# A mixture-of-experts kernel whose GpSimd loop turn begins with the next gather and scatters a tile that is one older

## The chip, the cores and the metric

The kernel runs on one core of a Trainium2 chip. The metric is the device time of one execution in microseconds (us), the median of several runs. The kernel before takes 2233.87 us (three runs, 2231.21 to 2238.36).

## The reference

The reference is one adaLN/FFN block over 4096 tokens (16 batches of 256) of 512 features, in float32. Cut to what matters:

```python
H = x @ W.T + lora(x, A[itok], B[itok], scalings[itok])        # 4096 x 512
scores = softmax(H @ gate_w.T)                                 # 64 experts
topk_w, topk_idx = top_k(scores, 6)                            # 6 experts a token
buf[e, pos] = H[token]                                         # capacity 768 rows an expert
eo = (silu(buf @ w_gate.T) * (buf @ w_up.T)) @ w_down.T        # 352 hidden features
y[token] += eo[e, pos] * weight                                # scatter-add back to the tokens
return x + y + shared_swiglu(H)
```

## The kernel before, in words

**First stage** (about the first 615 us). The kernel makes H, writes it to DRAM as `H_rows`, routes every token, writes each token's number and weight into its slot of `slot_token` (192 indirect DMAs of GpSimd), and adds the shared expert and the residual into the output `out_dram`. Slots that no token takes keep what the padding load put there: the number of one of 128 spare rows behind the 4096 tokens, with the weight 0. SyncE writes zeros into these spare rows of `H_rows` and `out_dram` at the start.

**Second stage** (from about 615 us to the end). The experts' rows are worked off in tiles of 128 slots; here there are 223 tiles for 64 experts, 2 to 5 tiles an expert. A table in DRAM and SBUF (`tab`) says for each tile which column of the index array `idxT` and of the weight array `wT` it has, and the number of the first tile of its expert (`first`). For tile g:

- GpSimd gathers the 128 rows of H into `xg` by an indirect DMA (`gather`, L901 to L911). It first copies the tile's index column into `idxc` (L907), since the DMA reads its indices there.
- TensorE transposes `xg` into `xt_ps` (L1068); ScalarE and VectorE split it into a high and a low part (`xgh` L969, `xgl` L1010); TensorE multiplies it with the gate and up weights into `g_ps` and `u_ps` (L107 to L109); ScalarE's silu (`gs` L986) and VectorE's product (`hm` L1035) follow; TensorE transposes `hm` (`ht_ps` L1095), ScalarE and VectorE split it (`hh` L991, `hl` L1042 and L1043), and TensorE multiplies it with the down weights into `o_ps`.
- VectorE scales `o_ps` by the routing weights into `eo` (`weigh`, L1024; two halves, used in turn). GpSimd adds `eo` to the output rows with an accumulating indirect DMA (`add_rows`, the scatter, L937), after it has copied the index column into `idxd` (L930).

TensorE's order in a turn is fixed: gate and up of tile g, transposes of the rows of tile g + 1, down of tile g - 1, transposes of the hidden part of tile g. VectorE's order is `hm` of g, `xgl` of g + 1, `weigh` of g - 1, `hl` of g, then the low parts `wl` of 2 to 4 pieces of the next expert's weights (L1030). ScalarE makes the high parts `wh` (L982). SyncE loads the experts' weights `w_raw` (L103), four loads of 544 KB an expert, each behind the landing of the one before; the first of the four waits until `wl` of an earlier expert has set the buffer free (`wl_ready`).

What sets the order around the change is written out by hand with semaphores. GpSimd's loop turn is `gather(g + 3)`, then `add_rows(g)`. `gather` waits until the rows' buffer has been transposed (`tx_done`), copies the indices, waits for that copy (`idx_ready`), and issues the DMA; `hold` (L62 to L65) puts a semaphore increment between the waits and the DMA. `add_rows` waits for the scatter of two tiles before, for all scatters of earlier experts (they may add to the same tokens) and for `eo_ready`. `weigh` waits for the scatter that read the same half of `eo` two tiles before. Before the loop there are two scatters of zeros (`add_nothing`, L912 to L923), which start the counts; the first three `weigh` wait for both of them.

Of the kernel before, what the change touches and what calls it, by code (L numbers as in the profile page):

```python
# [4 lines left out]
P = 128  # L5
TOK, D = 4096, 512
BATCH, SEQ = 16, 256
KD = D // P
E, TOPK = 64, 6
# [6 lines left out]
CT = CAP // P  # L16
# [12 lines left out]
C_ID, C_TRI, C_ONE, C_IOTA, C_G, C_TG, C_M, C_AD, C_P = 0, 128, 256, 384, 448, 960, 964, 972, 973  # L29
# [8 lines left out]
def moe_kernel(nc, xT, xn, WT, AT, BT, scal, idx, gwT, cst, pad, shg, shd, wE, out):  # L38
    f32, f32r, bf16, i32, u32 = (mybir.dt.float32, mybir.dt.float32r, mybir.dt.bfloat16,
                                 mybir.dt.int32, mybir.dt.uint32)  # L40
    ALU, ACT, AX = mybir.AluOpType, mybir.ActivationFunctionType, mybir.AxisListType

    H_d = nc.dram_tensor("H_rows", (TOK + P, D), f32).ap()
    HT_d = nc.dram_tensor("H_cols", (NG, P, KD, GRP), f32).ap()
# [3 lines left out]
    top = ExitStack()  # L50
    with top:
        def sb(ctx, name, shape, dt=f32):
            return ctx.enter_context(nc.sbuf_tensor(name, shape, dt))
# [27 lines left out]
        idxT = sb(top, "idxT", [P, NCOL], i32)  # L81
# [8 lines left out]
        xg = sb(top, "xg", [P, D])  # L90
        idxc = sb(top, "idxc", [P, 1], i32)
        w_loaded, wh_ready, wl_ready = sem("w_loaded"), sem("wh_ready"), sem("wl_ready")
# [19 lines left out]
        with ExitStack() as ctx:  # L112
# [150 lines left out]
            with nc.Block() as block:  # L263
                @block.sync
                def _(sp):
# [8 lines left out]
                    sp.dma_start(xraw[1][:], xT[1]).then_inc(x_loaded, 16)  # L274

                    for n in range(NCOL // P):
                        sp.dma_start(slot_d[n * P * P:(n + 1) * P * P, :].rearrange("(q p) a -> q (p a)", p=P),
                                     pad).then_inc(slot_padded, 16)
                    sp.wait_ge(zero_ready, 1)
                    for rows in (H_d, out):  # L280
                        sp.dma_start(rows[TOK:TOK + P, :], zero[:]).then_inc(pad_stored, 16)

# [28 lines left out]
                    def residual(j, par):  # L311
                        sp.dma_start(xres[par], x_rows[j]).then_inc(x_res, 16)

                    residual(0, 0)

                    def group(n, first, last):
# [22 lines left out]

                    group(0, True, False)  # L340

                    sp.wait_ge(tab_ready, 1)
# [13 lines left out]
                    sp.wait_ge(tab_loaded, 16)  # L356
                    sp.wait_ge(pad_stored, 32)

                @block.gpsimd
                def _(pool):  # L360
# [40 lines left out]
                    with pool.Fori(1, BATCH // 2) as i:  # L401
                        for par in range(2):
                            scatter(2 * i + par, par, i)

                    pool.wait_ge(h_stored, 16 * BATCH)
                    pool.wait_ge(pad_stored, 32)
                    pool.wait_ge(idxT_ready, 1)
                    pool.tensor_copy(idxc[:], idxT[:, 0:1]).then_inc(idx_ready, 1)
                    pool.wait_ge(idx_ready, 1)
                    hold(pool, "pool")  # L410
                    pool.indirect_dma_start(out=xg[:], out_offset=None, in_=H_d,
                                            in_offset=bass.IndirectOffsetOnAxis(ap=idxc[:], axis=0)).then_inc(xg_loaded, 16)

# [86 lines left out]
                def _(dve):  # L500
# [188 lines left out]
                    def tile_table():  # L689
# [21 lines left out]
                        tb.next(dve.tensor_scalar(nobody[:], T_, 0.0, None, ALU.is_equal))  # L711
                        tb.next(dve.tensor_tensor(qf[4][:], nobody[:], c[:, C_TG:C_TG + 4], ALU.mult))
                        tb.next(dve.tensor_tensor(qf[4][:], qf[4][:], G_, ALU.add))
                        tb.next(dve.scalar_tensor_tensor(qf[3][:], nobody[:], float(2 * NCOL), qf[3][:], ALU.mult, ALU.add))
# [136 lines left out]
        with ExitStack() as ctx:  # L851
# [25 lines left out]
            with nc.Block() as block:  # L877
# [14 lines left out]
                def _(pool):  # L892
# [5 lines left out]
                    def place_word(g):  # L898
                        word = pool.snap(field(pool, g, T_COL, 0, (1 << 18) - 1))
                        return word & 511, word >> 9  # L900

                    def gather(g):
                        col, _ = place_word(g)

                        pool.wait_ge(xg_loaded, 16 * g)
                        pool.wait_ge(tx_done, g)
                        pool.tensor_copy(idxc[:], idxT[:, bass.ds(col, 1)]).then_inc(idx_ready, 1)  # L907
                        pool.wait_ge(idx_ready, g + 1)
                        hold(pool, "pool")
                        pool.indirect_dma_start(out=xg[:], out_offset=None, in_=H_d,  # L910
                                                in_offset=bass.IndirectOffsetOnAxis(ap=idxc[:], axis=0)).then_inc(xg_loaded, 16)  # L911

# [28 lines left out]
                    pairs = pool.snap(all_but_three(pool) >> 1)  # L941
                    for g in range(1, 3):
                        gather(g)

# [3 lines left out]
                    with pool.Fori(0, pairs) as i:  # L948
                        for par in range(2):
                            gather(2 * i + par + 3)  # L950
                            add_rows(2 * i + par, par, i)

                    rest = pool.snap(pairs * 2)
                    for n in range(4):
                        if n < 2:
                            gather(rest + 3 + n)
                        add_rows(rest + n, n % 2, pairs + n // 2)
# [217 lines left out]
```

## Time and profile before

| what | value |
|---|---|
| median of 3 runs | 2233.87 us (2231.21 to 2238.36) |
| the profiled execution's own time | 2243.63 us |
| its span, first to last instruction | 2241.7 us |
| TensorE (PE) busy | 2126.8 us, 95% |
| VectorE (DVE) busy | 1191.0 us, 53% |
| ScalarE (ACT) busy | 813.3 us, 36% |
| GpSimd (POOL) busy | 1100.9 us, 49% |
| granted TensorE clock, mean | 0.985 of full speed |

The span is divided by engine. A row of a timeline says when an instruction began, how long it took, and in brackets how long its engine had sat idle before it and what ended that. An indirect DMA of GpSimd has two lengths: the time in which GpSimd makes it (in the timeline) and the time until its data have landed (in the chain of waits and in the landing line).

### The profile page before, as it was taken

The numbers are of one execution on the slowest core, as the hardware profiler recorded it, in microseconds if no ns is written. First come the engines' busy times: TensorE is split into PE (matmuls) and PEld (weight loads), VectorE is DVE, ScalarE is ACT, GpSimd is POOL, SyncE is SP. The second block draws the span as 40 slices with busy tenths as digits, with TensorE's granted clock in tenths as the row PEclk, the third lists the DMA queues.
The fourth block names the chain that finished last, engine by engine and source line by source line (L and its number), as shares of the span: only waits on it lengthen the run. The fifth ranks groups of instructions, "written<-read, shape, count | busy, mean of one in ns | idle before, by whom it ended". The sixth has DMA issues, their size and how long they took to land.

```text
span 2241.7 us, 49964 instructions
## 1 busy us (share of the span) xinstructions
PE 2126.8 (95%) x11667; PEld 1874.4 (84%) x11668; DVE 1191.0 (53%) x2328; ACT 813.3 (36%) x1701; POOL 1100.9 (49%) x1152
## 2 busy tenths in 40 slices
PE   7999999999989999999999999999999999999996
PEld 5787777777788888888888898888888889888886
DVE  7888522232345555555555555555555555555553
ACT  3343121121234434344443343344344444443442
POOL 5777770000045555554555555455555555555554
PEclk8999999999999999999999999999999999999998
DMA  6344221112466766667666666666666766666754
GB/s 235 119 124 137 58 81 56 56 56 75 134 149 156 172 147 165 163 158 176 165 155 152 169 152 151 155 162 164 155 165 174 174 166 163 169 161 166 177 130 70
DMA packets 122679, 320.01 MB, mean 143 GB/s; under 512 B 20513, under 2 KB 29473, under 8 KB 121442
## 3 DMA queue, kind: packets, MB, share of 16 engines
q1 hardware_dynamic: 64962, 196.82, 28.9%
q0 software_dynamic: 57696, 122.92, 27.9%
q8 instruction: 11, 0.18, 0.0%
q14 instruction: 10, 0.08, 0.0%
HBM read 234.54 MB, written 85.66 MB: 143 GB/s over the span
## 4 chain that ended last, share of the span: by engine, by line
PE 47%; DMA 18%; issue 4%; POOL 1%; POOLq 1%; DVE 0%; DVEq 0%; ACT 0%
DMA xg<-H_rows,idxc 13%; PE o_ps L107 5%; PE o_ps L108 5%; PE o_ps L109 5%; PE xt_ps L1068 5%; PE g_ps L107 5%; PE u_ps L107 4%; PE u_ps L109 4%; PE g_ps L108 4%; PE g_ps L109 4%; PE u_ps L108 4%; DMA out_dram<-eo,idxd 4%; PE ht_ps L1095 2%; POOL idxc L907 1%; POOLq L869 1%
## 5 line engine op out<-in xcount | busy, mean ns | idle before, releaser
L937 POOL DMA_INDIRECT out_dram<-eo,idxd x224 | 531.1, 2371 | 473.4 <-DVE eo L1024 228.0
L1024 DVE TENSOR_SCALAR eo<-o_ps,wT 128x512 f32 (+1 forms) x223 | 167.4, 751 | 413.4 <-DMA out_dram<-eo,idxd 213.9
L1030 DVE TENSOR_TENSOR wl<-w_raw,wh x512 | 343.2, 713 | 2.3 <-ACT wh L982 1.9
L910 POOL DMA_INDIRECT xg<-H_rows,idxc x224 | 231.3, 1033 | 195.6 <-POOL idxc L907 195.6
L107 PE MATMUL g_ps<-wh,xgh 128*128 128x352 f32 x892 | 310.5, 348 | 8.6 <-issue 6.8
L982 ACT CAST wh<-w_raw x512 | 302.6, 645 | 4.6 <-DMA w_raw<-wE_dram 2.4
L109 PE MATMUL u_ps<-wh,xgl 128*128 128x352 f32 x892 | 290.7, 326 | 0.0
L107 PE MATMUL u_ps<-wh,xgh 128*128 128x352 f32 x892 | 289.6, 325 | 0.0
L109 PE MATMUL g_ps<-wh,xgl 128*128 128x352 f32 x892 | 289.3, 324 | 0.0
L108 PE MATMUL g_ps<-wl,xgh 128*128 128x352 f32 x892 | 288.7, 324 | 0.0
L108 PE MATMUL u_ps<-wl,xgh 128*128 128x352 f32 x892 | 287.5, 322 | 0.0
L107 PE MATMUL o_ps<-wh,hh 128*128 128x512 f32 (+1 forms) x669 | 285.8, 427 | 1.8 <-DVE hl L1043 1.8
L986 ACT ACTIVATE gs<-g_ps 128x352 f32<-128x352 f32 x223 | 103.6, 465 | 459.9 <-PE u_ps L109 459.9
L108 PE MATMUL o_ps<-wl,hh 128*128 128x512 f32 (+1 forms) x669 | 266.4, 398 | 0.0
L109 PE MATMUL o_ps<-wh,hl 128*128 128x512 f32 (+1 forms) x669 | 265.4, 397 | 0.0
L1035 DVE TENSOR_TENSOR hm<-gs,u_ps 128x352 f32<-128x352 f32 x223 | 116.2, 521 | 229.5 <-ACT gs L986 228.9
L394 POOL DMA_INDIRECT slot_token<-pair_now,scI_now x192 | 204.3, 1064 | 67.8 <-issue 54.9
L991 ACT CAST hh<-ht_ps 128x256 fp32r<-128x256 f32 x223 | 83.4, 374 | 414.6 <-PE ht_ps L1095 414.6
L1010 DVE TENSOR_TENSOR xgl<-xt_ps,xgh 128x512 fp32r<-128x512 f32 x223 | 154.2, 691 | 85.6 <-ACT xgh L969 79.3
L1068 PE MATMUL xt_ps<-ident,xg 128*128 128x128 f32 x896 | 139.5, 279 | 63.1 <-DMA xg<-H_rows,idxc 60.0
L107 PEld LDWEIGHTS g_ps<-wh,xgh 128*128 128x128 f32 x892 | 168.3, 189 | 14.7 <-issue 13.9
L1068 PEld LDWEIGHTS xt_ps<-ident,xg 128*128 128x128 f32 x896 | 106.4, 141 | 86.2 <-DMA xg<-H_rows,idxc 79.4
(210 smaller groups left out, 3886.2 us busy)
## 6 DMA issues: line engine op xcount, KB each, us to landing
w_raw<-wE_dram SPq DMA_DIRECT2D x256, 544.0 KB, 4.4
xraw<-xT_dram SPq DMA_DIRECT2D x16, 512.0 KB
H_rows<-H_s SPq DMA_DIRECT2D x16, 512.0 KB
H_cols<-HT_s SPq DMA_DIRECT2D x16, 512.0 KB, 4.1
wt_raw<-H_cols SPq DMA_DIRECT2D x8, 1024.0 KB, 5.5
xraw<-xn_dram SPq DMA_DIRECT2D x32, 256.0 KB
out_dram<-xraw SPq DMA_DIRECT2D x32, 256.0 KB, 2.0
out_dram<-eo,idxd POOLq DMA_INDIRECT x226, 6.0
```

The costliest lines, as they stand in the source:

```text
L107: nc.tensor.matmul(out_, lh, rh, start=first, stop=False)
L108: nc.tensor.matmul(out_, lh, rl, start=False, stop=False)
L109: return nc.tensor.matmul(out_, ll, rh, start=False, stop=last)
L394: pool.indirect_dma_start(out=slot_d, out_offset=bass.IndirectOffsetOnAxis(ap=scI_now[par][:, n:n + 1], axis=0), in_=pair_now[par][:, i, k ...
L910: pool.indirect_dma_start(out=xg[:], out_offset=None, in_=H_d, in_offset=bass.IndirectOffsetOnAxis(ap=idxc[:], axis=0)).then_inc(xg_loaded ...
L937: pool.indirect_dma_start(out=out, out_offset=bass.IndirectOffsetOnAxis(ap=idxd[par][:], axis=0), in_=eo[:, par * D:(par + 1) * D], in_off ...
L982: act.copy(wh16[:, q % (2 * NCH), :], raw16[:, q % (2 * NCH), :]).then_inc(wh_ready, 1)
L1010: dve.tensor_tensor(xgl[:], xt_ps[:], xgh[:], ALU.subtract).then_inc(xgl_ready, 1)
L1024: dve.tensor_scalar(eo[:, bass.ds((g & 1) * D, D)], o_ps[:], wT[:, bass.ds(col, 1)], None, ALU.mult).then_inc(eo_ready, 1)
L1030: dve.tensor_tensor(wl16[:, q % (2 * NCH), :], raw16[:, q % (2 * NCH), :], wh16[:, q % (2 * NCH), :], ALU.subtract).then_inc(wl_ready, 1)
L1035: dve.tensor_tensor(hm[:], gs[:], u_ps[:, 0:F], ALU.mult).then_inc(hm_ready, 1)
L1068: last = nc.tensor.transpose(xt_ps[:, k * P:(k + 1) * P], xg[:, k * P:(k + 1) * P], ident[:])
```

## The change

1. There are two index buffers `idxc`. The index copy is taken out of `gather` and becomes `take_index(g, par)`, which runs one gather ahead. `gather` now only waits for the copy made earlier and for `tx_done`, and issues the DMA. The wait on the landing of the gather before is dropped.
2. Three gathers instead of two stand ahead of the two `add_nothing`. The loop turn is `gather(g + 4)`, `take_index(g + 5)`, `add_rows(g)`: the scatter is that of a tile one older than before.
3. The padding rows double (`H_rows` and the output have 256 spare rows). The slots of columns 384 and up, which no expert owns, get the second 128; `add_nothing` and the tile behind the last one use that part.
4. In the tile table, a tile that belongs to no expert now has `first` = 0 in place of its own number; one VectorE instruction goes.
5. SyncE's two stores of zeros at the start become four, and stand behind the batches' loop, after the first residual load; the wait for them follows the first group.

```diff
-        idxc = sb(top, "idxc", [P, 1], i32)
+        idxc = [sb(top, f"idxc{p}", [P, 1], i32) for p in range(2)]
...
                     for n in range(NCOL // P):
                         sp.dma_start(slot_d[n * P * P:(n + 1) * P * P, :].rearrange("(q p) a -> q (p a)", p=P),
-                                     pad).then_inc(slot_padded, 16)
-                    sp.wait_ge(zero_ready, 1)
-                    for rows in (H_d, out):
-                        sp.dma_start(rows[TOK:TOK + P, :], zero[:]).then_inc(pad_stored, 16)
+                                     pad[n * P >= E * CT]).then_inc(slot_padded, 16)
...
                     residual(0, 0)
+                    sp.wait_ge(zero_ready, 1)
+                    for rows in (H_d, out):
+                        for n in range(2):
+                            sp.dma_start(rows[TOK + n * P:TOK + (n + 1) * P, :], zero[:]).then_inc(pad_stored, 16)
...
-                        tb.next(dve.tensor_tensor(qf[4][:], nobody[:], c[:, C_TG:C_TG + 4], ALU.mult))
-                        tb.next(dve.tensor_tensor(qf[4][:], qf[4][:], G_, ALU.add))
+                        tb.next(dve.tensor_copy(qf[4][:], G_))
...
-                    def gather(g):
+                    def take_index(g, par):
                         col, _ = place_word(g)
-                        pool.wait_ge(xg_loaded, 16 * g)
+                        pool.tensor_copy(idxc[par][:], idxT[:, bass.ds(col, 1)]).then_inc(idx_ready, 1)
+                    def gather(g, par):
+                        pool.wait_ge(idx_ready, g + 1)
                         pool.wait_ge(tx_done, g)
-                        pool.tensor_copy(idxc[:], idxT[:, bass.ds(col, 1)]).then_inc(idx_ready, 1)
-                        pool.wait_ge(idx_ready, g + 1)
                         hold(pool, "pool")
                         pool.indirect_dma_start(out=xg[:], out_offset=None, in_=H_d,
-                                                in_offset=bass.IndirectOffsetOnAxis(ap=idxc[:], axis=0)).then_inc(xg_loaded, 16)
+                                                in_offset=bass.IndirectOffsetOnAxis(ap=idxc[par][:], axis=0)).then_inc(xg_loaded, 16)
...
-                    for g in range(1, 3):
-                        gather(g)
+                    take_index(1, 1)
+                    for g in range(1, 4):
+                        gather(g, g % 2)
+                        take_index(g + 1, 1 - g % 2)
...
                     with pool.Fori(0, pairs) as i:
                         for par in range(2):
-                            gather(2 * i + par + 3)
+                            gather(2 * i + par + 4, par)
+                            take_index(2 * i + par + 5, 1 - par)
                             add_rows(2 * i + par, par, i)
                     rest = pool.snap(pairs * 2)
+                    gather(rest + 4, 0)
                     for n in range(4):
-                        if n < 2:
-                            gather(rest + 3 + n)
                         add_rows(rest + n, n % 2, pairs + n // 2)
```

```order
L907 REGISTER_ALU [waits tx_done,xg_loaded]
L907 ISA
L907 COPY idxc<-idxT 128x1
L908 REGISTER_ALU
L910 DMA xg<-H_rows,idxc 128x512 [waits idx_ready]
L869 ISA
L869 TENSOR_LOAD tab
```

GpSimd, the first half of a loop turn, with the change, up to the scatter.

```order
L914 DMA xg<-H_rows,idxc 128x512 [waits tx_done]
L870 ISA
L870 TENSOR_LOAD tab
L870 ISA x2
L907 REGISTER_ALU
L907 ISA
L907 COPY idxc<-idxT 128x1
L870 ISA
L870 TENSOR_LOAD tab
L870 ISA x2
```

The index copy has moved behind the gather that it stood ahead of, and the scatter's way now has two table reads and two copies behind the gather's DMA, where it had one of each.

GpSimd, ahead of the loop, with the change; before, the two scatters of zeros stood behind the second gather and had no table read or index copy between.

```order
L914 DMA xg<-H_rows,idxc 128x512 [waits idx_ready,tx_done]
L870 TENSOR_LOAD tab
L870 ISA x2
L907 REGISTER_ALU
L907 ISA
L907 COPY idxc<-idxT 128x1
L919 COPY idxd<-idxT 128x1 [waits y_stored]
L925 DMA out_dram<-eo,idxd 4352x512 [waits idxd_ready,eo_zeroed]
L919 COPY idxd<-idxT 128x1
L925 DMA out_dram<-eo,idxd 4352x512 [waits added0,idxd_ready,eo_zeroed]
```

The gather in the first row is the third, where it was the second, and so the scatters of zeros stand one tile later.

## Rows read from the trace of the kernel before

**Rows 1.** The page: the span and TensorE's busy time (busy us, share, instructions).

```profile
span 2241.7 us, 49964 instructions
PE 2126.8 (95%) x11667; PEld 1874.4 (84%) x11668; DVE 1191.0 (53%) x2328; ACT 813.3 (36%) x1701; POOL 1100.9 (49%) x1152
```

**Rows 2.** Waits of TensorE from 645 to 2218 us: total us, times, longest.

```profile
PE xt_ps L1068 <- DMA xg<-H_rows,idxc: 57.1, 54, 2.4
```

**Rows 3.** Windows: busy us by engine (instructions), granted clock, DMA share, GB/s.

```profile
640.40:2217.94 1577.54, 1513.31 (x8800) 1385.94 (x8801) 870.07 (x1609) 643.13 (x1385) 839.62 (x881) 0.99 0.67 159
1215.97:1224.35 8.38, 8.38 (x40) 7.60 (x41) 3.40 (x6) 2.31 (x5) 3.42 (x4) 0.80 0.53 125
```

**Rows 4.** Timeline of two turns: start us, us, instruction, count [idle before, what ended it].

```profile
1200.43 0.60 PE L1068 MATMUL xt_ps<-ident,xg 128*128 128x128 f32 x4
...
1204.55 0.75 DVE L1024 TENSOR_SCALAR eo<-o_ps,wT 128x512 f32 x1 [2.17 <-issue]
...
1205.54 0.28 DVE L1043 TENSOR_TENSOR hl<-ht_ps,hh 96x128 fp32r<-96x128 f32 x1
...
1205.74 1.35 DVE L1030 TENSOR_TENSOR wl<-w_raw,wh  x2
...
1206.12 2.44 POOL L937 DMA_INDIRECT out_dram<-eo,idxd  x1 [1.77 <-DMA out_dram<-eo,idxd]
...
1207.19 0.60 PE L1068 MATMUL xt_ps<-ident,xg 128*128 128x128 f32 x4
...
1209.65 1.03 POOL L910 DMA_INDIRECT xg<-H_rows,idxc  x1 [0.87 <-POOL idxc L907]
...
1215.97 0.66 PE L1068 MATMUL xt_ps<-ident,xg 128*128 128x128 f32 x4 [1.86 <-DMA xg<-H_rows,idxc]
```

**Rows 5.** Chain of waits, same stretch: start us, us, what.

```profile
1209.65 6.28 DMA xg<-H_rows,idxc
```

**Rows 6.** Timeline of SyncE, 1209 to 1211 us: one of the four weight loads.

```profile
1209.93 0.33 SPq L103 DMA_DIRECT2D w_raw<-wE_dram  x1
```

**Rows 7.** Timeline of a turn in which GpSimd was free at the transposes' end.

```profile
1238.07 0.60 PE L1068 MATMUL xt_ps<-ident,xg 128*128 128x128 f32 x4
...
1238.97 0.20 POOL L907 COPY idxc<-idxT 128x1 int32 x1
...
1240.05 1.03 POOL L910 DMA_INDIRECT xg<-H_rows,idxc  x1 [0.87 <-POOL idxc L907]
...
1241.22 0.18 POOL L930 COPY idxd<-idxT 128x1 int32 x1
```

**Rows 8.** Tile eo, 645 to 2218 us: the scatters' time from issue to landing.

```profile
DMA to landing us min/median/max: 4.7/6.0/8.6
```

**Rows 9.** Timeline of GpSimd, first stage: indirect DMAs beside VectorE's work.

```profile
261.25 2.62 POOL L394 DMA_INDIRECT slot_token<-pair_now,scI_now  x1 [0.30 <-issue]
...
304.42 0.98 POOL L394 DMA_INDIRECT slot_token<-pair_now,scI_now  x1 [0.30 <-issue]
```

**Rows 10.** Timeline of VectorE over the same two: operations with both inputs in SBUF.

```profile
260.73 2.28 DVE L593 TENSOR_TENSOR wtl<-wt_raw,wth 128x2048 fp32r<-128x2048 f32 x1
...
304.71 0.69 DVE L631 TENSOR_TENSOR sml<-HT_s,smh 128x512 fp32r<-128x512 f32 x1 [0.69 <-ACT smh L485]
```

**Rows 11.** Timeline of the second stage's start: the scatters of zeros and what waits.

```profile
626.16 0.98 POOL L910 DMA_INDIRECT xg<-H_rows,idxc  x1 [0.82 <-POOL idxc L907]
...
628.23 1.63 POOL L921 DMA_INDIRECT out_dram<-eo,idxd  x1 [0.90 <-POOL idxd L915]
...
631.53 0.66 PE L1068 MATMUL xt_ps<-ident,xg 128*128 128x128 f32 x4 [1.02 <-DMA xg<-H_rows,idxc]
...
634.06 1.59 POOL L921 DMA_INDIRECT out_dram<-eo,idxd  x1 [4.01 <-issue]
...
639.14 0.75 DVE L1024 TENSOR_SCALAR eo<-o_ps,wT 128x512 f32<-128x512 f32 x1 [5.61 <-DMA out_dram<-eo,idxd]
...
640.40 1.01 PE L1068 MATMUL xt_ps<-ident,xg 128*128 128x128 f32 x4 [1.90 <-DMA xg<-H_rows,idxc]
```

**Rows 12.** Timeline of GpSimd at the end: the last scatters.

```profile
2222.90 1.61 POOL L937 DMA_INDIRECT out_dram<-eo,idxd  x1 [1.24 <-DMA out_dram<-eo,idxd]
...
2232.92 1.57 POOL L937 DMA_INDIRECT out_dram<-eo,idxd  x1 [3.92 <-DMA out_dram<-eo,idxd]
```

More of the change, by code:

```diff
@@ L41, in moe_kernel @@
     ALU, ACT, AX = mybir.AluOpType, mybir.ActivationFunctionType, mybir.AxisListType
-    H_d = nc.dram_tensor("H_rows", (TOK + P, D), f32).ap()
+    H_d = nc.dram_tensor("H_rows", (TOK + 2 * P, D), f32).ap()
     HT_d = nc.dram_tensor("H_cols", (NG, P, KD, GRP), f32).ap()
@@ L340, in _ @@
                     group(0, True, False)
+                    sp.wait_ge(pad_stored, 64)
                     sp.wait_ge(tab_ready, 1)
@@ L356, in _ @@
                     sp.wait_ge(tab_loaded, 16)
-                    sp.wait_ge(pad_stored, 32)
                 @block.gpsimd
@@ L405, in _ @@
                     pool.wait_ge(h_stored, 16 * BATCH)
-                    pool.wait_ge(pad_stored, 32)
+                    pool.wait_ge(pad_stored, 64)
                     pool.wait_ge(idxT_ready, 1)
-                    pool.tensor_copy(idxc[:], idxT[:, 0:1]).then_inc(idx_ready, 1)
+                    pool.tensor_copy(idxc[0][:], idxT[:, 0:1]).then_inc(idx_ready, 1)
                     pool.wait_ge(idx_ready, 1)
@@ L411, in _ @@
                     pool.indirect_dma_start(out=xg[:], out_offset=None, in_=H_d,
-                                            in_offset=bass.IndirectOffsetOnAxis(ap=idxc[:], axis=0)).then_inc(xg_loaded, 16)
+                                            in_offset=bass.IndirectOffsetOnAxis(ap=idxc[0][:], axis=0)).then_inc(xg_loaded, 16)
                 @block.scalar
@@ L900, in place_word @@
                         return word & 511, word >> 9
-                    def gather(g):
+                    def take_index(g, par):
                         col, _ = place_word(g)
-                        pool.wait_ge(xg_loaded, 16 * g)
+                        pool.tensor_copy(idxc[par][:], idxT[:, bass.ds(col, 1)]).then_inc(idx_ready, 1)
+                    def gather(g, par):
+                        pool.wait_ge(idx_ready, g + 1)
                         pool.wait_ge(tx_done, g)
-                        pool.tensor_copy(idxc[:], idxT[:, bass.ds(col, 1)]).then_inc(idx_ready, 1)
-                        pool.wait_ge(idx_ready, g + 1)
                         hold(pool, "pool")
                         pool.indirect_dma_start(out=xg[:], out_offset=None, in_=H_d,
-                                                in_offset=bass.IndirectOffsetOnAxis(ap=idxc[:], axis=0)).then_inc(xg_loaded, 16)
+                                                in_offset=bass.IndirectOffsetOnAxis(ap=idxc[par][:], axis=0)).then_inc(xg_loaded, 16)
                     def add_nothing(par):
@@ L1161 @@
         "cst": cst,
-        "pad": np.broadcast_to(np.stack([np.arange(TOK, TOK + P), np.zeros(P)], 1).astype(np.float32).reshape(1, 2 * P), (P, 2 * P)),
+        "pad": np.stack([np.broadcast_to(np.stack([np.arange(TOK, TOK + P) + n * P, np.zeros(P)], 1).astype(np.float32)
+                                         .reshape(1, 2 * P), (P, 2 * P)) for n in range(2)]),
         "shg": chunks(np.concatenate([L0_ffn_sh_gate[:FS5], L0_ffn_sh_up[:FS5], L0_ffn_sh_gate[FS5:], L0_ffn_sh_up[FS5:]], 0)).reshape(P, -1),
@@ L1169 @@
     args = [nc.dram_tensor(k, v.shape, mybir.dt.from_np(v.dtype), kind="ExternalInput").ap() for k, v in arrays.items()]
-    out = nc.dram_tensor("out_dram", (TOK + P, D), mybir.dt.float32, kind="ExternalOutput").ap()
+    out = nc.dram_tensor("out_dram", (TOK + 2 * P, D), mybir.dt.float32, kind="ExternalOutput").ap()
     moe_kernel(nc, *args, out)
```

## The prediction

> **What bounds the kernel now.** The first view is the page's list of engines: TensorE is busy for 2126.8 of 2241.7 us [rows 1], so a change of GpSimd's order can win only what TensorE spends waiting, and can lose whatever new waits reach it. The second is the list of TensorE's waits from 645 to 2218 us: the one large entry is the row transposes waiting for the gather, 57.1 us over 54 times, the longest 2.4 [rows 2]. A turn without a stall takes 1207.19 − 1200.43 = 6.76 us [rows 4]; the stretch of the 220 regular turns, 1577.54 us long [rows 3], gives 7.17 a turn. A wait can cost more than itself: the turn from 1215.97 to 1224.35 behind a wait of 1.86 [rows 4] took 8.38 with a granted clock of 0.80 [rows 3], some 1.7 above 6.76.
>
> Why the rows come late is read from the timeline. Times below are counted from the end of a tile's row transposes, which sets the buffer free. With GpSimd free, the transposes end at 1238.67, the index copy runs at 1238.97 and the gather at 1240.05 [rows 7]: 1.38. With GpSimd still inside a scatter (1206.12 + 2.44 = 1208.56), the transposes of 1207.79 are answered by a gather at 1209.65 [rows 4]: 1.86. That gather was 6.28 us under way [rows 5], with a weight load issued at 1209.93 beside it [rows 6], and so landed at 1215.93, to be used at 1215.97. The next transposes could have begun 6.76 − 0.60 = 6.16 after the last ones ended, so an offset of 1.4 to 1.9 and a flight of over 4.7 make a wait.
>
> **Term 1, the gather's offset.** The index copy with its round trip leaves the way between the transposes and the gather. What stays is semaphore, sequencer work and issue. The rows have it as 0.87 from the end of an index copy to its gather [rows 4, 7], and as 0.82 from the end of `eo` (1204.55 + 0.75) to its scatter at 1206.12 [rows 4]. I take 0.85 to 0.9, against 1.38 or more now, so about 0.5 earlier. Each of the 54 waits shrinks by that: 54 × 0.5 = −27. Ends: 0, if the rows meet the loads as before, and −57, the whole of it.
>
> **Term 2, the clock.** Of waits like the one of 1.86, with its 1.7 lost, I count on four being shortened below the point where the turn behind suffers: −7. Ends 0 and −9.
>
> **Term 3, the scatter.** Behind the gather, GpSimd now reads the table and copies an index for the next gather, and then does the same for the scatter. Today the scatter's copy starts 1.17 after the gather (1241.22 − 1240.05) [rows 7]. A second read with copy is at most as long, and I take 1.0. Behind the last copy the issue takes about 0.35 of register work and 0.82. With the gather at 0.87 and its copy, that puts the scatter at about 4.5 (4.35 to 4.9); today one of two tiles on starts at 1206.12 − 1201.03 = 5.1 [rows 4]. But it now belongs to a tile one turn older. Landing takes 6.0 in the median and 8.6 at most [rows 8], so it lands at 10.5 or later, while the `weigh` that wants the same half of `eo` could begin one turn on at 6.76 + 1204.55 − 1201.03 = 10.3 [rows 4]. What was an ample reserve becomes about none.
>
> How long the scatter occupies GpSimd depends on where it meets VectorE's `wl`, which starts at 1205.74, or 4.71 [rows 4]. Begun inside `wl`, the scatter took 2.44 [rows 4], against 1.61 with nothing beside it [rows 12]. The first stage has the same twice. An indirect DMA begun at 261.25, inside `wtl` (260.73 to 263.01), took 2.62; one begun at 304.42, just ahead of `sml` at 304.71, took 0.98, and `sml` its usual 0.69 [rows 9, 10]. At 4.5 the scatter is ahead of `wl` and takes 1.6, so I expect the short form in most turns.
>
> The price then lies with the first tile of each expert (62 in these turns), whose scatter waits for the landing of the one before. Its end on GpSimd is 4.5 + landing + 0.87 + 1.6: with 6.0 that is 13.0, ahead of the next transposes' end at 13.5, with the middle of the upper half (7.3) 14.3, with 8.6 it is 15.6. So half of them, 31, delay the next gather, by 0.8 at the middle; I take half of that as reaching TensorE, since only 54 of 220 gathers are waited for today: 31 × 0.4 = +12. Ends: 0 (all land by the median) and 31 × 1.1 = +35 (all at the maximum, half of 2.1).
>
> **Term 4, the start.** Now two gathers stand ahead of the scatters of zeros, which are issued at 628.23 and 634.06; the first `weigh` waits for both until 639.14, and the transposes of 640.40 run after that [rows 11]. The first of them follows the gather of 626.16 by 2.07 [rows 11]. With the third gather ahead, it must follow the transposes that end at 632.2: 632.6 or so for the gather, 635.7 for the first with the extra copies, 641.5 for the second and 646.6 for `weigh`, 7.5 later. Of that TensorE feels 7, as one turn of other work cannot be drawn forward. Ends +4 and +9.
>
> **Term 5, the rest.** The end gets one more scatter, with 1.61 and 1.57 for those there and issued behind each other's landing from 2222.90 to 2232.92 [rows 12]. The last real tile's scatter still waits for its own `eo`, and the added one can lie before it: 0, within ±1.5. SyncE's stores of zeros move behind a residual load in the first stage, the pad's second value and the VectorE instruction that goes lie there too; the first scatter that needs the zeros comes after 600 us. All these are hidden at zero, and would cost a microsecond or two if their cover went.
>
> Sum: −27 − 7 + 12 + 7 = −15. The profiled execution has a span of 2241.7 and a time of 2243.63, which is 9.8 above the median of 2233.87. Against its own time the sum gives 2228.6; against the median, 2219.
>
> **The rivals.** First, **slower: the scatter falls inside `wl`.** It decides at 4.71: if the two reads and copies take 0.25 longer than I put them, the scatter begins after `wl` has, and is held to its end. Then it takes 2.4 to 3.1 and lands at 4.75 + 0.8 to 1.5 + 6.0, thus 11.5 or later, beyond the 10.3 of `weigh`. `hl` stands behind `weigh` on VectorE, and TensorE's next down products wait for `hl`. GpSimd also holds the next gather back. I keep −10 of term 1 and −7 of term 2, take the bad end of term 3, +35, and the start's +7: +25, so 2259. For it speaks that the reserve is only 0.2 us, and that my sum of steps is from rows of another order; against it, that the sum takes each read and copy in full, one behind the other.
>
> Second, **the whole of the waiting goes.** If loads no longer fall beside the gathers, then all 57 and the clock's 8.5 go, with +6 for late scatters and +7 for the start: −52, so 2182. Against it: a flight of 6.28 with a gather at 0.87 still lands at 7.15, a microsecond past 6.16, so loads and gathers would have to part; for it, that a load's time is set by `wl`, which this change may shift against the gathers.
>
> Third, **the gathers gain nothing.** A load is issued when `wl` of an earlier expert has ended, and `wl` stands in TensorE's turn as the gather does. If TensorE's turns shrink, the loads come earlier with them, and the flights that meet one stretch by what the gather was moved. Then 0 + 0 + 12 + 7 = +19: 2253. The row for it is the 6.28 [rows 5] with the load 0.28 behind the gather [rows 6].
>
> Fourth, **a blocked `wl`.** A scatter begun ahead of `wl` could hold VectorE as well as be held by it. From 4.71 to 4.5 + 1.6 = 6.1 is 1.4. VectorE has some of this to spare; taking a third as lost in one turn of each expert is 62 × 0.45 = 28 more, while the short scatters make term 3 nearly 0: −27 − 7 + 28 + 7 = about 0, so 2235. The `sml` of 0.69 [rows 10] beside the DMA of 304.42 [rows 9] speaks against it. (The Trainium skill, SBUF — State Buffer, section "SBUF: two separate sides", has this as a rule: the port pair that VectorE and GpSimd share is an exclusive lock, held for a whole instruction by whichever starts first, while the other fully blocks. By that rule the DMA of 261.25 being held agrees, the `sml` that ran on does not, and the time would be the 2235 of this rival.)
>
> **How the numbers follow.** Forecast 0.45 (own range −35 to −2), slower 0.22, the whole wait gone 0.14, no gain 0.12, blocked `wl` 0.07. The predicted time is the forecast's 2219. The range, 2188 to 2258, takes in the forecast with the ends of its terms, the third and fourth rivals, about half of the first, and part of the second, and leaves out 0.2. A measurement here tells about 0.3% from no change, 6.7 us. Faster by more than that: most of the forecast, all of the second, some 0.52 after the forecast's upper end is taken off. Slower: most of the first and third, 0.32. The fourth and the forecast's upper end make 0.16 within.
>
> **What would show it.** In the changed kernel's trace the gather should begin 0.85 to 0.9 after the transposes, TensorE's wait for rows fall to about 30 us, and the scatter begin about 4.5 and take 1.6. The start's `weigh` should come at about 646.6. The first rival would show scatters of 2.4 to 3.1, `eo` waiting for landings and TensorE waiting for `hl`; the third, flights longer by half a microsecond; the fourth, `wl` of over 0.8 a piece. The forecast fails if the scatter's start is off by 0.25, or if loads and gathers meet otherwise than now.

## The result, and the profile after

The changed kernel takes 2168.73 us (2166.08 to 2170.35, four runs) against 2236.11 (2231.21 to 2239.64) for the kernel before beside it: 67 us less, a ratio of 0.968 with a 95% interval of 0.9657 to 0.9704. Its profiled execution took 2167.37, with a span of 2165.3.

The page's list of engines of the changed kernel:

```profile
span 2165.3 us, 49628 instructions
...
PE 2102.9 (97%) x11667; PEld 1863.3 (86%) x11668; DVE 1189.2 (55%) x2327; ACT 811.6 (37%) x1701; POOL 925.4 (43%) x1152
```

The window that answers to the first of [rows 3], in the same columns, and TensorE's waits over the regular turns, which answer to [rows 2]:

```profile
638.53:2142.29 1503.76, 1489.94 (x8802) 1374.91 (x8800) 869.72 (x1611) 642.04 (x1386) 664.28 (x881) 1.00 0.70 167
```

```profile
PE xt_ps L1074 <- DMA xg<-H_rows,idxc: 4.6, 8, 1.0
PE g_ps L107 <- issue: 0.8, 1, 0.8
```

The 220 turns take 73.8 us less. (The two profiled executions, of 2243.63 and 2167.37, lie 76.3 apart, the medians 67.) TensorE's idle time in them (the window's length less its busy time) goes from 64.2 to 13.8, and 8.4 of what stays is one wait at the start. The waits for gathered rows fell from 57.1 us in 54 to 4.6 in 8. The same number of matmuls is busy 23.4 us less. Part of that is waiting too: ahead of a wait the last matmul is drawn with its whole length of 0.32, where matmuls begin 0.16 apart, so 46 waits fewer are 46 × 0.16 = 7 us. Another 7 is in the 24 gate and up matmuls of a turn, of which the down products take 3 back (last section). And 7 are the clock, read from windows in the same columns, the first before, the second changed:

```profile
1036.50:1039.90 3.40, 3.19 (x10) 2.70 (x11) 0.69 (x1) 0.59 (x1) 0.89 (x2) 0.50 0.88 118
651.60:2142.29 1490.69, 1485.28 (x8788) 1371.43 (x8787) 866.15 (x1604) 641.02 (x1384) 658.93 (x876) 1.00 0.70 168
```

In the kernel before, four waits for rows (2.39, 1.86, 2.24 and 2.33) were each followed by 3.4 us at a granted clock of 0.50, which is 1.2 GHz; a fifth, of 2.17, was not. At half speed 3.4 us cost 1.7, and four of them 7. The changed kernel's clock is 1.00 from 651.60 to the end of its turns. Some 5 us are not assigned.

GpSimd is busy 175 us less with the same 1152 instructions. The timeline of one turn of the changed kernel shows where:

```profile
871.51 0.60 PE L1074 MATMUL xt_ps<-ident,xg 128*128 128x128 f32 x4
...
872.98 1.02 POOL L914 DMA_INDIRECT xg<-H_rows,idxc  x1 [2.17 <-issue]
...
874.00 0.20 POOL L907 COPY idxc<-idxT 128x1 int32 x1
...
874.43 0.18 POOL L934 COPY idxd<-idxT 128x1 int32 x1 [0.23 <-issue]
...
874.94 0.75 DVE L1030 TENSOR_SCALAR eo<-o_ps,wT 128x512 f32 x1 [1.49 <-PE o_ps L109]
...
875.82 1.60 POOL L941 DMA_INDIRECT out_dram<-eo,idxd  x1 [1.20 <-DVE eo L1030]
...
876.14 1.34 DVE L1036 TENSOR_TENSOR wl<-w_raw,wh  x2
```

Counted from the transposes' end (872.11), the gather starts at 0.87, as forecast. The scatter starts at 3.71, not 4.5, and takes 1.60, since it begins 0.32 ahead of `wl`. The bracket names `eo`, but this scatter adds an older tile; what it follows is its index copy, whose end lies 1.21 ahead of it. `weigh` begins at 2.83 and `wl` at 4.03, where 3.52 and 4.71 were read [rows 4]. The tile `eo` over the same turns, to be set beside [rows 8]:

```profile
L941 POOL DMA_INDIRECT out_dram<-eo,idxd x219: 1603/1604/2205, 660.1 to 2141.2; - x110
...
DMA to landing us min/median/max: 4.6/4.9/6.7
```

The median scatter takes 1.60, and lands after 4.9 in place of 6.0. The start answers to [rows 11]:

```profile
633.20 0.97 POOL L914 DMA_INDIRECT xg<-H_rows,idxc  x1 [5.17 <-PE xt_ps L1074]
...
635.39 1.61 POOL L925 DMA_INDIRECT out_dram<-eo,idxd  x1 [0.91 <-POOL idxd L919]
...
641.01 1.58 POOL L925 DMA_INDIRECT out_dram<-eo,idxd  x1 [3.81 <-DMA out_dram<-eo,idxd]
...
646.12 0.75 DVE L1030 TENSOR_SCALAR eo<-o_ps,wT 128x512 f32<-128x512 f32 x1 [12.37 <-DMA out_dram<-eo,idxd]
...
647.54 0.77 PE L107 MATMUL o_ps<-wh,hh 128*128 128x512 f32 x1 [8.41 <-DVE hl L1049]
```

`weigh` comes at 646.12 (forecast 646.6), and TensorE waits 8.4 for what is behind it on VectorE.

### The profile page after: what moved, and what is told of

Read it like the earlier page. It is cut to its first block, busy times and chain, and to the rows that moved or that the text cites. A ratio compares the mean times of both kernels' runs of the same rounds, so it can differ in the third digit from the quotient of the medians.

```text
span 2165.3 us, 49628 instructions
## 1 busy us (share of the span) xinstructions
PE 2102.9 (97%) x11667; PEld 1863.3 (86%) x11668; DVE 1189.2 (55%) x2327; ACT 811.6 (37%) x1701; POOL 925.4 (43%) x1152
## 4 chain that ended last, share of the span: by engine, by line
PE 66%; DMA 4%; issue 1%; POOLq 0%; POOL 0%; DVE 0%; ACT 0%; DVEq 0%
PE o_ps L107 7%; PE o_ps L109 7%; PE o_ps L108 7%; PE g_ps L107 7%; PE g_ps L109 6%; PE u_ps L109 6%; PE u_ps L108 6%; PE g_ps L108 6%; PE u_ps L107 6%; PE xt_ps L1074 5%; PE ht_ps L1101 3%; DMA xg<-H_rows,idxc 3%; DMA out_dram<-eo,idxd 1%; POOLq L870 0%; POOL out_dram L941 0%
## 5 line engine op out<-in xcount | busy, mean ns | idle before, releaser
L941 POOL DMA_INDIRECT out_dram<-eo,idxd x224 | 361.2, 1613 | 281.8 <-DVE eo L1030 186.1
L108 PEld LDWEIGHTS g_ps<-wl,xgh 128*128 128x128 f32 x892 | 168.9, 189 | 0.0
L109 PEld LDWEIGHTS g_ps<-wh,xgl 128*128 128x128 f32 x892 | 168.4, 189 | 0.0
L107 PEld LDWEIGHTS u_ps<-wh,xgh 128*128 128x128 f32 x892 | 168.2, 189 | 0.0
```

Source lines behind the costliest of these rows:

```text
L107: nc.tensor.matmul(out_, lh, rh, start=first, stop=False)
L108: nc.tensor.matmul(out_, lh, rl, start=False, stop=False)
L109: return nc.tensor.matmul(out_, ll, rh, start=False, stop=last)
L941: pool.indirect_dma_start(out=out, out_offset=bass.IndirectOffsetOnAxis(ap=idxd[par][:], axis=0), in_=eo[:, par * D:(par + 1) * D], in_off ...
```

## The experiments

Each ratio is to the kernel before, run beside it.

**The copy alone.** The kernel before with two index buffers:

```diff
...
                     with pool.Fori(0, pairs) as i:
                         for par in range(2):
-                            gather(2 * i + par + 3)
+                            gather(2 * i + par + 3, 1 - par)
+                            take_index(2 * i + par + 4, par)
                             add_rows(2 * i + par, par, i)
...
```

> The kernel before with two index buffers and the index copy one gather ahead; the scatter stays that of the newer tile. Theory S (half of the gain is the gather's earlier start, the other half the scatter that starts ahead of wl, is short and lands earlier, so that the next gather is not behind it): the gather starts 0.88 after the transposes, the scatter still starts behind eo and inside wl and takes 2.4, flights stay at a mean of 4.3, TensorE's wait for rows falls from 57 to 20 to 30 us: about 2203 us, ratio 0.985. Rival O (the gather's earlier start is all): the waits go to about 5 and the time to 2160 to 2165, ratio 0.967, as the later start of the changed kernel is not in it.

Measured: 2215.93 us, 0.991 (0.9883 to 0.9938). In the trace the waits are

```profile
PE xt_ps L1076 <- DMA xg<-H_rows,idxc: 31.3, 43, 2.5
```

The gather starts at 0.89 in the median, and the scatter still takes 2.4. The rival is out. Theory S had the waits nearly right and the time 13 us too low: the flights did not stay at 4.3, they grew to 4.7 (table below).

**The older tile, with the copy back ahead of the gather.**

```diff
-                        pool.wait_ge(idx_ready, g + 1)
                         pool.wait_ge(tx_done, g)
+                        take_index(g, par)
+                        pool.wait_ge(idx_ready, g + 1)
...
```

> The changed kernel with the index copy back in front of the gather. Theory S: gather offset 1.38; the scatter, without a second copy ahead of it, starts about 3.9 to 4.2 after the transposes, close to the start of wl at 4.0. If it is ahead of wl, it takes 1.6, flights have a mean of 4.05 as in the changed kernel, waits are 15 to 25 us: 2195 to 2200 us, ratio 0.98. If it falls inside wl, it takes 2.4 and the time is 2230 to 2240. Rival O: with the old offset the waits are the old 50 to 57, and the start costs 7: 2240, ratio 1.00, and the scatters are short.

Measured: 2246.59 us, 1.0036 (1.0011 to 1.0062). The edit also moved the table read behind the wait, so the gather came at 1.96, and with that its waits were 57.8 us. So the run does not price the copy; it does show that a gather 0.6 later than in the kernel before brings the old waits back even with the older tile. It was repeated with the gather of the kernel before, word for word:

```diff
...
-                    take_index(1, 1)
                     for g in range(1, 4):
-                        gather(g, g % 2)
-                        take_index(g + 1, 1 - g % 2)
+                        gather(g)
...
-                            gather(2 * i + par + 4, par)
-                            take_index(2 * i + par + 5, 1 - par)
+                            gather(2 * i + par + 4)
                             add_rows(2 * i + par, par, i)
...
```

> The changed kernel with the kernel before's gather (table read ahead of the wait, index copy behind it); the run older_alone had the table read behind the wait too, which put its gather at 1.95. Theory S (scatter ahead of wl, short, lands early, so gathers fly shorter): gather offset 1.38, scatter at offset plus 2.5 = 3.9 after the transposes, just ahead of wl at 4.0, 1.6 long; flights 4.0 in the mean; waits for rows 15 to 25; with the start's +7 about 2200 us, ratio 0.98 to 0.985. Rival: at 3.9 the margin of 0.1 to wl does not hold, scatters take 2 or more, wl and weigh are late, 2235 to 2250.

Measured: 2175.78 us, 0.971 (0.9665 to 0.9755). Scatters and waits:

```profile
L938 POOL DMA_INDIRECT out_dram<-eo,idxd x219: 1603/1604/2251, 661.6 to 2147.7; - x110
```

```profile
PE xt_ps L1068 <- DMA xg<-H_rows,idxc: 6.7, 15, 1.5
```

With a gather as late as ever (1.36) the older tile's scatter alone brings all but 7 us of the gain, the later start included. This is more than theory S gave it.

**The scatter later.** The changed kernel with one, then two, idle reads of the table ahead of the scatter's own (shown with one):

```diff
                             take_index(2 * i + par + 5, 1 - par)
+                            place_word(2 * i + par)
                             add_rows(2 * i + par, par, i)
```

> The changed kernel with one more read of the table on GpSimd ahead of the scatter's own (the run late_scatter had two). The scatter's start moves from 3.71 to some 4.3 to 4.5 after the transposes, past the start of wl at 4.02. If the start against wl is the point that decides (theory S): the scatters take over 1.6 in many turns, land about 1 us later, flights lengthen towards 4.5, waits of 10 to 25 us come back: 2180 to 2215. If the loss of late_scatter (2265) came only from its weigh and hl being late (scatter at 5.4), a scatter at 4.4 with landing at 9.4 is still ahead of weigh and the time stays at 2165 to 2175.

> The changed kernel with two more reads of the table on GpSimd ahead of the scatter's own (nothing left out). The scatter starts about 1.0 later, at 4.7 after the transposes, inside wl (4.0 to 5.4). Theory S: it takes 2.4, lands at 10 or later, gathers beside a load fly 5.5 to 6 again, the waits for rows go from 5 back to 20 to 30 us: 2190 to 2197 us, ratio to the changed kernel 1.01 to 1.013 (0.98 to before). Rival O: the gather still starts 0.88 after the transposes, so the waits and the time stay within 5 us of the changed kernel's 2169.

Measured: 2229.79 us, 0.9945 (0.9921 to 0.9969), with one read; 2265.24, 1.0118 (1.0087 to 1.015), with two. A turn with one read:

```profile
1299.81 0.60 PE L1075 MATMUL xt_ps<-ident,xg 128*128 128x128 f32 x4
...
1304.80 1.35 DVE L1037 TENSOR_TENSOR wl<-w_raw,wh  x2
...
1304.91 2.72 POOL L941 DMA_INDIRECT out_dram<-eo,idxd  x1 [1.21 <-DVE eo L1031]
...
1311.30 0.75 DVE L1031 TENSOR_SCALAR eo<-o_ps,wT 128x512 f32 x1 [2.82 <-DMA out_dram<-eo,idxd]
```

The scatter at 4.50 begins 0.11 behind `wl` and takes 2.72; the next `weigh` waits for a landing and begins 4.17 after its own transposes (1307.13) in place of 2.83. TensorE's waits:

```profile
PE xt_ps L1075 <- DMA xg<-H_rows,idxc: 28.8, 41, 2.0
PE o_ps L107 <- DVE hl L1050: 7.4, 16, 0.7
```

So 0.8 us of delay on GpSimd costs 61 us, and 1.6 cost 97, with gathers at 0.89 in the median all the time. With one read, 91 of 219 scatters take over 1.9, where the changed kernel has 1: the edge is the start of `wl`, as theory S had it. With two reads the median scatter starts at 5.36, often behind `wl`'s pieces, and takes 1.6 again; there the late landing adds its own harm, and TensorE's waits for `hl` are 21.0 us in 45. Both losses were larger than theory S gave.

**`wl` behind the scatter.** The kernel before, GpSimd's order untouched, with idle reads of the table on VectorE between `hl` and `wl`, five at first, then two as shown; the same on the copy-alone kernel:

```diff
                         if not last:
+                            for _ in range(2):
+                                field(dve, g, T_COL, 0, (1 << 18) - 1)
                             split_weights(word)
```

> The kernel before with five more reads of the table on VectorE between hl and wl, so that wl starts at about 5.3 to 5.6 after the transposes in place of 4.4, and the scatter at 4.9 is ahead of it though nothing of GpSimd's order is changed. If the hold of the scatter by wl is what makes it land late and the gathers fly long: scatters of 1.6, landing about 1 us earlier, waits for rows 57 down to 25 to 35, 2200 to 2215. If the hold does no harm and only the scatter's earlier start helps: 2230 to 2245. If wl itself becomes late for hm: slower than 2245, with waits of TensorE for hm or wl.

> The run copy_alone (2216) with the same five reads of VectorE between hl and wl: the index copy is ahead, the scatter is the newer tile's, but short. If the hold by wl is the main harm, the scatter lands at 9.9, 2.3 after the next gather instead of 2.9, waits fall from 31 to 10 to 15, and the time to 2185 to 2195. If only the start of the scatter matters, it stays at 2210 to 2220.

With five reads, 2410.97 and 2411.59 us: `wl` fell into the next turn and made `hm` late. TensorE's waits in the first:

```profile
PE ht_ps L1097 <- DVE hm L1035: 87.4, 157, 1.7
...
PE xt_ps L1070 <- DMA xg<-H_rows,idxc: 8.0, 14, 1.0
```

All scatters took 1.6 there and the waits for rows were down to 8.0, but in turns of 7.66 us in the median, so the times tell nothing of the hold. With two reads:

> As late_wl on the kernel before, with two reads in place of five (the five put off wl into the next turn and made hm late, 2411 us): wl starts about 1.0 later, at 5.4 after the transposes, and its three pieces end at about 7.5, where hm wants to start. If the hold of the scatter by wl is what makes gathers fly long: scatters at 4.9 are 1.6 long, land about 1 us earlier, waits for rows fall from 57 to 15 to 30, 2195 to 2215, as long as hm is not late. If the hold does no harm: 2230 to 2245 with waits of 45 or more.

> As copy_late_wl, with two reads: the index copy ahead, the scatter the newer tile's at 4.9 but short. If the hold is the main harm, waits fall from 31 to under 12 and the time from 2216 to 2180 to 2195; if only the scatter's earlier start matters, 2210 to 2220.

Measured: 2190.15 us, 0.9784 (0.9745 to 0.9824), and 2186.79, 0.9764 (0.9718 to 0.9809). A turn of the first, and its waits:

```profile
1201.29 1.60 POOL L937 DMA_INDIRECT out_dram<-eo,idxd  x1 [2.08 <-DVE eo L1024]
...
1201.61 1.44 DVE L1030 TENSOR_TENSOR wl<-w_raw,wh  x2 [0.63 <-issue]
```

```profile
PE xt_ps L1070 <- DMA xg<-H_rows,idxc: 14.9, 23, 1.6
```

Idle work on VectorE makes the kernel before some 50 us faster, because the scatter now starts ahead of `wl`. The reads put the weight loads later too, but no fewer of the loads' packets begin during a gather's flight (97 in the mean against 88). So the hold of the scatter by `wl` was the larger harm, not the tile: 51 us against the 63 of the older tile, whose scatter is also free of the hold. With it gone, the earlier index copy is worth nothing that can be told here (2187 against 2190).

**What a wait needs beside the scatter.** The kernel before with small loads, which leave out fifteen sixteenths of the weights from the third expert on:

```diff
-                sp.dma_start(w_raw[:, a:a + LD], wE[e, :, n * LD:(n + 1) * LD]).then_inc(w_loaded, 16)
+                m = LD if isinstance(e, int) else LD // 16
+                sp.dma_start(w_raw[:, a:a + m], wE[e, :, n * LD:n * LD + m]).then_inc(w_loaded, 16)
```

> The kernel before with the weight loads of experts 2 and up cut to a sixteenth of their columns: all later experts are computed with mostly stale weights. Both theories need a load beside a gather for a wait, so flights should be 3.5 to 3.7, the waits for rows (57 us) go to under 3, and the time falls by 57 plus what lies behind the waits (the slowed clock, the first products of an expert): 2160 to 2172. If the scatter alone holds the gathers, waits of 20 or more stay: 2190 or above.

Measured: 2173.29 us, 0.9693 (0.9648 to 0.9738). The scatters were as long as before, and the waits gone:

```profile
L938 POOL DMA_INDIRECT out_dram<-eo,idxd x218: 1604/2437/3713, 657.2 to 2142.2; - x109
```

```profile
PE xt_ps L1069 <- DMA xg<-H_rows,idxc: 0.3, 1, 0.3
```

Loads as they were, scatters cut, on the copy-alone kernel:

```diff
-                        pool.indirect_dma_start(out=out, out_offset=bass.IndirectOffsetOnAxis(ap=idxd[par][:], axis=0),
-                                                in_=eo[:, par * D:(par + 1) * D], in_offset=None,
+                        pool.indirect_dma_start(out=out, out_offset=bass.IndirectOffsetOnAxis(ap=idxd[par][0:16], axis=0),
+                                                in_=eo[0:16, par * D:(par + 1) * D], in_offset=None,
```

> The run copy_alone with scatters of 16 rows in place of 128: seven eighths of every tile's additions to the output are left out. Theory S: the gather's rows wait behind the scatter's in GpSimd's queue; with a scatter that lands early the flights fall from a mean of 4.7 to about 4.0, without a load to 3.4, TensorE's wait for rows from 31 to under 8, and the time from 2216 to 2150 to 2165. Rival (the loads alone lengthen the flights, the scatter only follows them): flights stay at 4.5 to 4.7, waits at 25 to 31, 2205 to 2215.

Measured: 2164.03 us, 0.9657 (0.9612 to 0.9701), with waits of 5.9 us in 3. Nearly as many gathers as in the copy-alone run met a load's start (37 against 44, counted as in the table below), but these flew 4.34 in place of 5.66, and the others 3.58 in place of 4.43. Loads became faster too without the scatters' bytes (3.8 from issue to landing in place of 4.6). In the mean, flights are 3.6 with late scatters and small loads, 3.7 with small scatters and full loads, and 4.3 to 4.7 with both: a wait needs both.

**The parts held to be free, and the start.** First the kernel before with points 3 to 5 of the change.

> The kernel before with points 3 to 5 of the change alone (the doubled padding rows, first = 0 for tiles that belong to no expert, SyncE's stores of zeros moved). All theories: no difference, 2230 to 2242, ratio 0.997 to 1.003. A clear gain or loss here would be a part of the change that I held to be free.

Measured: 2237.65 us, 0.9998 (0.9971 to 1.0025): no difference. Its trace has waits for rows of 48.5 us in 51, where that of the kernel before, in a slower execution, has 57.1; so one trace gives the waits of this kernel to some 9 us. Then the changed kernel with its scatters of zeros set apart:

```diff
                         gather(g, g % 2)
                         take_index(g + 1, 1 - g % 2)
-
-                    pool.wait_ge(y_stored, 16 * (TOK // P))
-                    for par in range(2):
-                        add_nothing(par)
+                        if g == 1:
+                            pool.wait_ge(y_stored, 16 * (TOK // P))
+                        if g < 3:
+                            add_nothing(g - 1)
```

> The changed kernel with its two scatters of zeros set apart: the first behind the first gather in the loop's lead, the second behind the second gather, both ahead of the third. If the +7 at the start is the scatters of zeros standing behind the third gather, weigh of the first tile comes at about 635 to 637 in place of 646, the wait of TensorE of 8.4 goes, and the time falls by 8 to 11 us: 2158 to 2161. If the start is bound by something else, it stays at 2169.

Measured: 2158.88 us (2158.01 to 2159.03), 0.9651 (0.9625 to 0.9677): the fastest of all, 10 us under the changed kernel. The first `weigh` is now

```profile
636.34 0.75 DVE L1030 TENSOR_SCALAR eo<-o_ps,wT 128x512 f32<-128x512 f32 x1 [0.98 <-PE o_ps L109]
```

and the wait of 8.4 is gone.

**One table over the runs**, worked out from every gather's and scatter's start, the loads' starts and the last semaphore event of each transfer, in us. "Landing" is the last scatter's landing counted from the gather's start. "Met" are gathers with a weight load issued between 0.5 ahead of and 1.0 behind their start.

| run | time | gather at | scatter at | landing | flight, mean | met: count, flight | waits for rows |
|---|---|---|---|---|---|---|---|
| before | 2236 | 1.37 | 4.92 | 2.36 | 4.33 | 43, 5.60 | 57.1 |
| copy alone | 2216 | 0.89 | 4.88 | 2.92 | 4.68 | 44, 5.66 | 31.3 |
| changed, one idle read | 2230 | 0.89 | 4.58 | 2.20 | 4.73 | 53, 5.72 | 28.8 |
| copy alone, late `wl` | 2187 | 0.88 | 4.42 | 1.80 | 4.52 | 59, 5.58 | 19.3 |
| before, late `wl` | 2190 | 1.36 | 4.42 | 1.33 | 4.13 | 35, 5.07 | 14.9 |
| older tile only | 2176 | 1.36 | 3.81 | 0.64 | 3.95 | 43, 4.62 | 6.7 |
| changed | 2169 | 0.89 | 3.82 | 1.14 | 4.06 | 36, 4.88 | 4.6 |

Among runs with the same start of the gather, the earlier the scatter lands, the shorter the gather flies; only the copy alone and the one idle read lie together (4.68 and 4.73). A gather that meets a load flies 5.6 to 5.7 in the runs whose scatters land at 1.8 or later, 5.1 where they land at 1.3, and 4.6 to 4.9 where they land by 1.2. Loads meet gathers no less: with the older tile only, as many gathers meet one as before (43; 36 in the changed kernel), and the load packets that begin during a flight are 88 in the mean before, 94 with the older tile only and 100 in the changed kernel. So fewer meetings do not explain the shorter flights.

The packets of GpSimd's queue, 128 of 2 KB a scatter and 64 of 4 KB a gather, show where in the flight. From the gather's start to its first packet the mean is 1.75 with small loads, 1.94 in the changed kernel, 2.13 in the kernel before and 2.45 with the copy alone. Moving the gather itself forward only brings it closer behind the scatter, so the copy alone gave back 0.35 of its 0.5 us in flight, nearly all of it ahead of the first packet. Of gathers that meet a load, the stretch from the first packet to the end of the last is 2.58 before, 2.57 with the copy alone, 2.03 in the changed kernel and 1.38 with scatters of 16 rows.

## Why the prediction was wrong, step by step

The direction was forecast and the size was not: −15 against −67, outside the range.

- **Term 3, the scatter, is the step that failed.** It was priced at +12, with a gain excluded, since I looked only at what the later landing could delay. The sum of its start, 4.5 (its parts add up to 4.4), took each read and copy in full; the second copy came 0.43 behind the first, not 1.0, so it starts at 3.8. Against the 4.71 of `wl` this would have been ample, but `weigh` and `wl` moved forward themselves, by 0.7 in the turns shown (last section). The price did not come either: 3 gathers of 219 start 0.6 or more later than the others, not 31. The short form in every turn was forecast. What it does was not: it takes the scatter out of the next gather's way. The older tile alone is worth 63 us net of the later start.
- **Term 1** had the offset (0.87) and not the worth. It left the flights as they were, 54 × 0.5 = −27. In the copy-alone run 26 us of waits went, near the 27, though the flights grew; but its trace and that of the kernel before are of executions 35 us apart, where the medians are 22 apart. With the hold gone, the copy is worth 7 at most. In the changed kernel 52.5 us of waits went, most of it by shorter flights: the older tile alone left 6.7 with the gather as late as ever.
- **Term 2** was −7, for four waits shortened until the turn behind does not suffer. So it came: the four stretches at a clock of 0.50 are gone, which is 7 us (first section). The 1.7 of the one turn read is 8.38 − 6.76 = 1.62. No run sets the clock apart.
- **Term 4** was +7: the transposes of the fifth tile moved from 648.77 to 655.75, 6.98 later, and the run that undoes it gained 10. Right, if a little low. (The gather came at 633.20, 0.8 behind the transposes as in term 1, not at 632.6.)
- **Term 5** at zero stands: the run with the padding alone shows no difference, and the end did not move by more than 1 us.
- **The rivals.** The second, all waiting gone at 2182, is what happened in the trace, for a reason I did not give: the loads still meet the gathers, but the flights are shorter. It lacked the waits hidden in busy time and 6 us of first products of an expert, whose wait went from 6.8 to 0.8: `wl` had ended 3.3 or more ahead of each, but a slow read of TensorE's own stands there (last section). The first was right as a mechanism and did not occur: with the scatter pushed into `wl` by one idle read and past it by two, its 2259 became a measured 2230 and 2265. What kept it away was a margin of 0.2 to 0.3 us. The third is out, as flights fell. The fourth is out: `wl` beside a scatter begun ahead of it takes 1.34 for two pieces. (The Trainium skill, SBUF — State Buffer, section "SBUF: two separate sides", gives the shared port pair to whichever of a VectorE operation with two SBUF inputs and a GpSimd operation starts first, and blocks the other. The 2.72 and 2.44 agree, with VectorE first; the 1.34, with GpSimd first, does not.)

## What to carry to other kernels

Where one software queue carries two kinds of transfers, ask of each what the other still has under way when it starts; moving a transfer forward can be paid back in its flight. Place GpSimd's DMA issues against VectorE's long SBUF operations, not only against their data: ahead of such an operation by 0.3 us, or inside it, was worth 61 us here. And price a part of a change alone: of two edits made together, the one that looked like a cost was most of the gain.

## What the runs showed of the hardware

- GpSimd's indirect DMAs share one queue by the page's queue list of the changed kernel:

```profile
q0 software_dynamic: 57696, 122.92, 30.1%
```

  Gathers with no load issued within 3 us of their start flew 3.4 in the changed kernel, where the scatter had landed 1.0 after it in the median, and 3.9 in the copy-alone run, where it landed at 2.7: the gather behind it is late without any load.
- VectorE's read of the table ahead of `weigh` took 0.30 in all turns but one of the changed kernel, where the scatter had left GpSimd 2.9 us before in the median. In the kernel before it took up to 1.0, and over 0.33 in 84 of 219 turns, nearly all of them with a scatter that had ended 0.4 to 1.5 us earlier. `weigh` begins 1.0 behind the end of this read in 212 of the 219. So `weigh` and `wl` came forward, by 0.7 in the turns shown and by 0.37 in the median, though nothing of VectorE's was changed. A read by TensorE's sequencer, of an expert's bound once for two experts, shows the same, before and changed (ns, least, median, most):

```profile
L1119 PEldq TENSOR_LOAD <-bnd x31: 297/369/1100, 678.3 to 2165.5; - x31
L1125 PEldq TENSOR_LOAD <-bnd x31: 297/299/317, 684.4 to 2090.0; - x31
```

  Each of the 14 waits that make the 6.8 us at `g_ps` stands behind such a read of 0.52 us or more. What slows the reads was not tried.
- In each profile of a kernel with the second index buffer, the 24 gate and up matmuls of a turn take 3.78 us in the median from first to last start, in those without it 3.81, and the nine down products 1.955 against 1.942 (3.76 for the gate and up matmuls in the copy-alone kernel with five reads, whose `hm` was late). This was not expected and is open; it is some 4 us over the kernel net.
